# Attention look-ups in a graph network: one fp32 matmul per slot, and block numbers loaded eight pairs at a time

**Trace summary.** The page is one execution under the profiler, slowest core; times in us unless marked ns, Lnnn a source line. Parts: engine busy times, 40 slices in busy tenths (PEclk is TensorE's granted clock), DMA queues, the critical chain, the costliest instruction groups (busy, mean ns, idle before and its releaser), DMA issues. The chain is left out here.

```text
span 4505.7 us, 75249 instructions
## 1 busy us (share of the span) xinstructions
PE 3179.5 (71%) x14837; PEld 2029.4 (45%) x14837; DVE 3112.5 (69%) x8081; ACT 2547.4 (57%) x7710; POOL 2950.5 (65%) x3014
## 2 busy tenths in 40 slices
PE   0699999999999965666666666656466666656650
PEld 0444444444444564444444454444344445444440
DVE  4899999999999755555555565568455556556569
ACT  1599999999999522444444444444344444444442
POOL 2076666666666203777777777746777777777746
PEclk7899999999999987777777777778677777778775
DMA  3333333333333224544554554524444455455435
GB/s 112 127 99 98 98 98 97 98 98 98 97 98 97 80 79 128 142 138 134 142 142 130 142 141 128 143 62 139 131 140 137 135 143 142 132 141 141 130 96 152
DMA packets 274535, 541.37 MB, mean 120 GB/s; under 512 B 73060, under 2 KB 161887, under 8 KB 274144
## 3 DMA queue, kind: packets, MB, share of 16 engines
q0 software_dynamic: 134912, 376.36, 30.6%
q1 hardware_dynamic: 132212, 154.29, 10.7%
q10 hardware_dynamic: 7020, 6.40, 0.4%
HBM read 495.47 MB, written 41.31 MB: 119 GB/s over the span
## 5 line engine op out<-in xcount | busy, mean ns | idle before, releaser
L1084 POOL DMA_INDIRECT arena<-h_rows,idx x1856 | 1859.8, 1002 | 828.9 <-issue 528.9
L1228 PE MATMUL ps<-arena,z 128*128 128x264 f32 x3712 | 1250.0, 485 | 131.5 <-DVE arena L1334 131.1
L681 POOL DMA_INDIRECT arena<-y_rows,idx x928 | 899.4, 969 | 563.9 <-ACT arena L712 258.6
L1342 DVE TENSOR_TENSOR z<-ps,z 128x264 f32 x928 | 396.1, 427 | 999.3 <-PE ps L1228 990.3
L1228 PEld LDWEIGHTS ps<-arena,z 128*128 128x128 f32 x3712 | 819.1, 237 | 299.4 <-DVE arena L1334 160.6
L710 ACT ACTIVATE arena<-arena 128x128 f32<-128x128 f32 x2784 | 903.6, 390 | 0.0
L755 PE MATMUL ps<-arena 128*128 128x512 f32 x1856 | 872.3, 592 | 0.0
L1148 ACT ACTIVATE z<-z 128x256 f32<-128x256 f32 x928 | 380.7, 410 | 518.4 <-PE ps L1228 516.9
L1140 ACT ACTIVATE z<-iota,dst_x 128x128 f32<-128x128 f32 x1856 | 641.4, 393 | 24.4
L1334 DVE TENSOR_TENSOR arena<-arena,z 128x520 f32<-128x520 f32 x928 | 638.8, 689 | 0.0
L755 PEld LDWEIGHTS ps<-arena 128*128 128x128 f32 x1856 | 353.1, 190 | 444.7 <-issue 341.9
(11 more groups left out here) (224 smaller groups left out, 3376.8 us busy)
## 6 DMA issues: line engine op xcount, KB each, us to landing
z<-lo_rows SPq DMA_DIRECT2D x116, 512.0 KB, 5.6
arena<-h_rows,idx POOLq DMA_INDIRECT x1856
arena<-y_rows,idx POOLq DMA_INDIRECT x928, 2.8
z<-seg_rows SPq DMA_DIRECT2D x232, 64.0 KB
h_rows<-arena SPq DMA_DIRECT2D x98, 132.0 KB, 1.7
arena<-h_rows SPq DMA_DIRECT2D x98, 132.0 KB, 2.2
res_rows<-z SPq DMA_DIRECT2D x98, 128.0 KB, 1.7
arena<-res_rows SPq DMA_DIRECT2D x98, 128.0 KB, 2.1
```

The source lines that it names most:

```text
L681: pool.indirect_dma_start(out=ring[:, r, :], out_offset=None, in_=s.y_rows, in_offset=bass.IndirectOffsetOnAxis(ap=rows_of[:, u, n:n + 1], ...
L1084: pool.indirect_dma_start(out=ring[:, u * SCORED + n, :], out_offset=None, in_=h_rows, in_offset=bass.IndirectOffsetOnAxis(ap=s.idx[:, u, ...
L1228: last = t.matmul(ps[:, bank[q % 4], 0:ROW], sel[:, q % SELS, k, :], ring[:, u * SCORED + 2 * q + k, :], start=(k == 0), stop=(k == 1))
L1342: v.tensor_tensor(dst, ps[:, bank[q % 4], 0:ROW], dst, ALU.add).then_inc(z_ok, 1)
```

**Old kernel.**

| what | value |
|---|---|
| median of 3 runs | 4521.18 us (4512.47 to 4522.49) |
| the profiled execution's own time | 4507.59 us |
| its span | 4505.7 us |
| busy share of the span | PE 71%, DVE 69%, ACT 57%, POOL 65% |
| convolution, 100 to 1500 us: busy us of 1400 | PE 1346.02, DVE 1304.87, ACT 1313.14, POOL 893.53 |
| attention, 2000 to 2200 us: busy us of 200 | PE 131.88, DVE 115.63, ACT 90.70, POOL 153.36 |
| one gather of the attention layers (L1084) | mean 1002 ns, 1,856 of them |

**Computes.**

```python
def _gat_conv(x, W, att_src, att_dst, b, src, dst):
    h = (x @ W).reshape(n, HEADS, HID)
    a_s = jnp.einsum('nhc,hc->nh', h, att_src)
    a_d = jnp.einsum('nhc,hc->nh', h, att_dst)
    e = jax.nn.leaky_relu(a_s[src] + a_d[dst], NEG_SLOPE)
    m = jax.ops.segment_max(e, dst, num_segments=n)
    ex = jnp.exp(e - m[dst])
    denom = jax.ops.segment_sum(ex, dst, num_segments=n)
    alpha = ex / denom[dst]
    msg = h[src] * alpha[:, :, None]
    out = jax.ops.segment_sum(msg, dst, num_segments=n)
    return out.reshape(n, HEADS * HID) + b
```

**Modification.** The scores are used as they stand, in fp32; the one-hot matrix becomes fp32 as well, and a slot takes one matmul in place of three. The splitting at the start of each layer is dropped. Block numbers are loaded into registers for eight pairs at once, on TensorE (look-ups) and on VectorE (sums of the attention layers, and of the convolution).

```diff
+def blocks_of_pairs(nc, s, eng, engine):
+    held = {}
+    def block(pair):
+        first = pair // 8 * 8
+        if first not in held:
+            held.clear()
+            _, held[first] = nc.values_load_multi_w_load_instructions(
+                s.blk[0:1, 2 * first:2 * first + 16:2], engines=(engine,), min_val=0, max_val=BLOCKS - 1,
+                skip_runtime_bounds_check_because="setup counts blocks up to BLOCKS - 1")
+        return held[first][pair - first]
+    return block
...
             def add(pair):
-                block = dve.value_load(s.blk[0:1, bass.ds(pair * 2, 1)], min_val=0, max_val=BLOCKS - 1)
+                block = block_of(pair)
...
-    hot = part(HALF * P, BF16).rearrange("p (u e) -> p u e", u=2)
+    hot = part(2 * HALF * P).rearrange("p (u e) -> p u e", u=2)
...
-    parts = part(BLOCKS * 8 * PARTS // 2, BF16).rearrange("p (k q n) -> p k q n", q=PARTS, n=8)
+    scores = s.asd[:, :, :].rearrange("p k n -> p (k n)")
...
-            pe.wait_ge(parts_ok, 1)
+            block_of = blocks_of_pairs(nc, s, pe, mybir.EngineType.PE)
             def look_up(g, u, q):
-                block = pe.value_load(s.blk[0:1, bass.ds(pair * 2, 1)], min_val=0, max_val=BLOCKS - 1)
+                block = block_of(pair)
...
-                    for w in range(PARTS):
-                        last = t.matmul(looked[:, :, n], hot[:, i, e:e + P], parts_flat[:, bass.ds(block * (8 * PARTS) + 8 * w, 8)],
-                                        start=(w == 0), stop=(w == PARTS - 1), skip_group_check=True)
+                    last = t.matmul(looked[:, :, n], hot[:, i, e:e + P], scores[:, bass.ds(block * 8, 8)], start=True, stop=True, skip_group_check=True)
...
             def rescale(g):
-                block = dve.value_load(s.blk[0:1, bass.ds(g * SCORED, 1)], min_val=0, max_val=BLOCKS - 1)
+                block = block_of(g * STEPS_IN)
...
             def add(g, q):
-                block = dve.value_load(s.blk[0:1, bass.ds(pair * 2, 1)], min_val=0, max_val=BLOCKS - 1)
+                block = block_of(pair)
...
-            step(v.tensor_copy(parts[:, :, 0, :], s.asd[:, :, :]))
-            step(v.tensor_copy(wide, parts[:, :, 0, :]))
-            step(v.tensor_tensor(rest, s.asd[:, :, :], wide, ALU.subtract))
-            step(v.tensor_copy(parts[:, :, 1, :], rest))
-            step(v.tensor_copy(wide, parts[:, :, 1, :]))
-            step(v.tensor_tensor(rest, rest, wide, ALU.subtract))
-            v.tensor_copy(parts[:, :, 2, :], rest).then_inc(parts_ok, 1)
```

More of the change, by code:

```diff
@@ L36 @@
 SELS = 4
-PARTS = 3
 BIG = 1e30
@@ L777, in _ @@
             dve.wait_ge(zero_ok, 1)
+            block_of = blocks_of_pairs(nc, s, dve, mybir.EngineType.DVE)
             iota2 = s.iota[:, :].unsqueeze(1).broadcast_to([P, 2, P])
@@ L1024, in gat_edges @@
 def gat_edges(nc, s, h_rows):
-    idx_ok, parts_ok, hot_ok, look_ok, own_ok, asc_ok, tr_ok, scan_ok, max_ok, maxT_ok = (s.sem(n) for n in
-        ("idx_ok", "parts_ok", "hot_ok", "look_ok", "own_ok", "asc_ok", "tr_ok", "scan_ok", "max_ok", "maxT_ok"))
+    idx_ok, hot_ok, look_ok, own_ok, asc_ok, tr_ok, scan_ok, max_ok, maxT_ok = (s.sem(n) for n in
+        ("idx_ok", "hot_ok", "look_ok", "own_ok", "asc_ok", "tr_ok", "scan_ok", "max_ok", "maxT_ok"))
     diff_ok, ex_ok, tail_ok, fall_ok, f_ok, f1_ok, scale_ok, factor_ok, zero_ok = (s.sem(n) for n in
         ("diff_ok", "ex_ok", "tail_ok", "fall_ok", "f_ok", "f1_ok", "scale_ok", "factor_ok", "zero_ok"))
-    abs_ok, sel_ok, msg_ok, agg_ok, z_ok, dv, up_ok = (s.sem(n) for n in
-        ("abs_ok", "sel_ok", "msg_ok", "agg_ok", "z_ok", "dve_step", "up_ok"))
+    abs_ok, sel_ok, msg_ok, agg_ok, z_ok, dv = (s.sem(n) for n in
+        ("abs_ok", "sel_ok", "msg_ok", "agg_ok", "z_ok", "dve_step"))
     seg_in, lin_in, lo_in = ([s.sem(n) for _ in range(2)] for n in ("seg_in", "lin_in", "lo_in"))
@@ L1045, in gat_edges @@
     away = part(2 * 2 * P).rearrange("p (b k n) -> p b k n", b=2, k=2)
-    hot = part(HALF * P, BF16).rearrange("p (u e) -> p u e", u=2)
+    hot = part(2 * HALF * P).rearrange("p (u e) -> p u e", u=2)
     lo_bc = part(HALF * P, BF16).rearrange("p (u e) -> p u e", u=2)
     seg = part(2 * 4 * P).rearrange("p (u t e) -> p u t e", u=2, t=4)
-    parts = part(BLOCKS * 8 * PARTS // 2, BF16).rearrange("p (k q n) -> p k q n", q=PARTS, n=8)
-    parts_flat = parts.rearrange("p k q n -> p (k q n)")
-    rest = part(BLOCKS * 8).rearrange("p (k n) -> p k n", n=8)
-    wide = part(BLOCKS * 8).rearrange("p (k n) -> p k n", n=8)
+    scores = s.asd[:, :, :].rearrange("p k n -> p (k n)")
     x3 = part(3 * P).rearrange("p (t n) -> p t n", t=3)
@@ L1252, in _ @@
             v = nc.vector
-            step = Chain(dve, up_ok)
+            block_of = blocks_of_pairs(nc, s, dve, mybir.EngineType.DVE)
             chain = Chain(dve, dv, CHAINED)
```

**Predicted.** It took GpSimd's gathers to bound the attention layers and TensorE the convolution; about 1 us more per group fitted into 9 us to spare and VectorE's convolution saving was worth perhaps 3 us, so 4,519 us, range 4,490 to 4,550 us.

**Effect.** Change in run time: +2.3%.

The kernel became slower: 4619.95 us (median, 4613.46 to 4623.3) against 4516.31 us for the kernel before beside it, a ratio of 1.0226 (95% interval 1.0215 to 1.0237), 103.6 us more.

What follows compares the result with a forecast made beforehand.

Steps and rivals of the forecast that it cites:

- What bounds the kernel: Attention layers: GpSimd's gathers one after another, TensorE and VectorE waiting; convolution: TensorE streaming without a gap.
- about 1 us dearer: TensorE's look-ups in the attention layers: net about 1 us more a group, with 9 us to spare.
- 5.4 us more for weight loads: TensorE's look-ups, 32 slots a group: two fp32 loads of 237 ns replace three bf16 loads of 102 ns.
- 4.3 us back from register loads: TensorE, attention group: 0.54 us stand before every second look-up, eight times a group; most of it goes.
- the stand on register loads: TensorE, attention layers: 0.54 us on the register load before every second look-up, 4.3 us a group.
- fits beside the gathers too: VectorE, attention layers: fp32 one-hot may take two to four times its 0.74 us, twice a group, without delaying gathers.
- the rival: Attention gathers: longer one-hot holds one gather a further 0.5 us each, 58 us over 116, 4,579 us; slower 0.24.

**Why the prediction was wrong.**

**The outcome and its main cause.** The change made the kernel 103.6 us slower (4619.95 against 4516.31 us), because VectorE's instructions held up GpSimd's gathers for longer. The attention layers are a chain of 1,856 gathers with only their usual 0.3 us between them, and these gathers took 1859.8 us before and 1955.9 us after. The fp32 one-hot is the largest part: it takes 1.31 us where the bf16 one took 0.77 us, and gathers of 2.09 us stand beside it where 0.95 us is the rule. Put alone into the old kernel it cost 51.6 us; all but taken out of the changed kernel, it gave 76.6 us back. The second part is VectorE's block numbers, loaded eight at a time: VectorE stands 1.15 us ahead of each group's first factor (by which it rescales the running sums), the one-hots come at another point of the gathers' rhythm, and with these loads put back to single ones the changed kernel took 4573.31 us, 46.6 us less. The parts don't add up to a sum, since both act through the same overlaps.

**What bounds the kernel: right.** The prediction named GpSimd as the bound in the attention layers and TensorE in the convolution. The convolution's TensorE time didn't move (1346.02 and 1346.12 us of 1400), and the first gather of the attention layers began 1.6 us later than before, though VectorE had 16.7 us less to do there.

**TensorE: off in size, and no gather waited for it.** The prediction made the fp32 look-ups about 1 us dearer in a group of 32 slots that had 9 us to spare: 5.4 us more for weight loads, 4.3 us back from register loads. The two loads of a look-up took 318 ns each (at a granted clock of 0.62, from 2000 to 2200 us) and not the 237 ns taken from the collecting matmuls, so the same sum gives 32 x (636 - 306) = 10.6 us; the stand on register loads, read from one place, was 165.6 / 58 = 2.9 us a group over the whole trace. TensorE's idle time before a group's transposition fell from 564.4 / 58 = 9.7 to 211.4 / 58 = 3.6 us. The slack held: no gather waited for TensorE longer than 0.3 us, and with the look-ups in full and the one-hot nearly left out the kernel took 4543.4 us.

**The step that failed: "fits beside the gathers too".** The prediction let the longer one-hot cost nothing, as VectorE ran beside the gathers and waited. It had the row that spoke against this: a gather of 1.56 us beside a 0.74 us one-hot. Read with its start, that row shows a hold to the end of VectorE's instruction: the gather ended at 2400.28 us, the one-hot at 2400.16. It stood as the rival, "116 one-hots would add 58 us, 4,579 us", with a chance of 0.24 for slower. That rival's mechanism is what happened, and its price was good for the one-hot's length alone. Take as a gather's excess its duration over the undisturbed 0.949 us: with the fp32 one-hot alone, the excess beside one-hots grew from 20.6 to 86.3 us, 0.57 us a one-hot where the rival had 0.5. In the whole change it grew to 107.3 us; the further 21.0 us came with what moved the one-hots against the gathers, the batched loads above all: with VectorE's loads in the attention layers single again it was 82.4 us.

**A term that was missing.** In the attention layers the batched loads were priced on TensorE alone, as a saving. On VectorE a single load had been hidden (5.1 us of idle time in all ahead of the first factor, over 58 groups), eight of them were not (66.7 us). That stand itself is off the path; what it moves is not. In the old kernel the batched loads alone cost 15.6 us with one-hots no longer than before.

**What a gather needs, as the runs show it.** A gather that begins more than 0.1 us into VectorE's one-hot ends 0.81 to 0.82 us after it, so all but its first 0.13 us waits. One that is under way can be held as well: it then ends 0.12 us after the single-source one-hot, so its last step waited. That goes by how far it is: 0.09 or 0.70 us under way it was held, 0.53 us under way it was not, and then the one-hot took 1.47 us in place of 1.27. The same numbers made by an instruction with two tensors (2.29 us) never held the last step: a gather 0.70 us under way ended in the middle of that one-hot, whereas gathers that began in it took up to 2.93 us. That kernel took 4709.84 us. VectorE's additions to the sums, of which one input lies in PSUM, hold none: in the changed kernel 100 gathers began in one with neither a one-hot nor a further VectorE instruction beside their start, and none took longer than 0.95 us. The Trainium skill, SBUF — State Buffer, "Who interferes with whom", says that VectorE and GpSimd share a pair of SBUF ports: a VectorE instruction in a two-port mode, if it comes first, shuts GpSimd out for its whole length, and one with two SBUF inputs contends with GpSimd instructions that read SBUF, not with those that only write. The trace agrees with both: the single-source one-hot holds beginning and end, the two-tensor one the beginning alone. But a gather doesn't count as one whole there, since one that was 0.70 us under way still waited for a one-hot that began after it. What a gather does in these two steps no run here tells by name.

**What stays open.** With the one-hot nearly left out, 27.5 us over the kernel before remain. There the excess of gathers away from one-hots was 116.6 us against 80.3 before, 105.6 us of it (76.7 before) in gathers that begin in a message, VectorE's scaling of the rows, which is a two-tensor instruction of 0.69 us. TensorE's longer look-ups may have moved the messages against the gathers' rhythm: with all register loads single, the changed kernel took 11.4 us more than the old one with the fp32 one-hot (4578.96 against 4567.54 us), with 13.3 us more of such excess. Moving the messages alone wasn't tried. Why the batched loads cost 15.6 us in the old kernel and 41.0 us in the changed one is shown no further than that the one-hots there are longer.

**What to carry to other kernels.**

When GpSimd's gathers are the bound, the length, form and place of VectorE's instructions belong on the path, even if no semaphore ties them; here those that hold were the single-source one from SBUF to SBUF and those with two inputs in SBUF. Look in the timeline at how gathers end against the VectorE instructions beside them. Doubling the output's width of a long single-source instruction can cost there even where VectorE has time to spare: here it made each of 116 one-hots 0.54 us longer, and put in alone it cost 51.6 us. Loads of several registers at once aren't free either: on an engine that hid single ones, look for the stand that a batch makes, and at what comes right behind it.

**What the runs showed of the hardware that was not expected.**

- A two-tensor VectorE instruction holds a gather that begins in it, until 0.82 us after its end; as a longer replacement (2285 ns against 1311 ns) it raised the gathers' sum from 1955.9 to 2060.8 us.
- Eight batched register loads made VectorE stand 1.15 us, whereas single ones were hidden (66.7 against 5.1 us of idle time over 58 groups).
- TensorE's granted clock fell in the attention layers (0.76 to 0.62 from 2000 to 2200 us) while its busy time rose from 131.88 to 170.41 us. The four collecting matmuls of a pair took 1.13 us between look-ups before (granted clock 1.00 from 2401 to 2409 us, 2.4 GHz) and 2.11 us after (0.50 from 2428 to 2448 us, 1.2 GHz). No gather waited for TensorE longer than 0.3 us for it.
